# Laying out the operands of the mode products block by block in a Fourier neural operator kernel

## The diff under test

The layouts are made one block of 8 modes at a time, with the same number of elements in all: per block, three VectorE instructions and one of ScalarE, each a quarter as long in elements. Blocks 0 to 4 are laid out first (on VectorE, the two spreads of the pointwise weight go between block 0 and block 1). From then on VectorE lays out block g + 5 ahead of `product(g)`, and ScalarE lays it out behind `take_block(g)`. TensorE waits per block in place of per half; an operand quarter is written again once block g - 8 is filled; SyncE counts 8 layouts per chunk in place of 2.

```diff
@@ -365,17 +365,17 @@
             return mix_base(l)[g % 3] + (g % 3 == 0) + g // 3 + 1
-        def lay_x(tile, half):
-
-            return tile.rearrange("p (b m) -> p m b", m=MODES)[:, half * 32:(half + 1) * 32]
-
-        def laid_x(tile, h):
-
-            return tile.rearrange("p (m h b) -> p h m b", h=2, b=B)[:, h]
-
-        def lay_w(tile, half):
-
-            return tile.rearrange("p (o m) -> p m o", m=MODES)[:, half * 32:(half + 1) * 32]
+        def lay_x(tile, g):
+
+            return tile.rearrange("p (b m) -> p m b", m=MODES)[:, g % 8 * 8:(g % 8 + 1) * 8]
+
+        def laid_x(tile, h, g):
+
+            return tile.rearrange("p (m h b) -> p h m b", h=2, b=B)[:, h, g % 4 * 8:(g % 4 + 1) * 8]
+
+        def lay_w(tile, g):
+
+            return tile.rearrange("p (o m) -> p m o", m=MODES)[:, g % 8 * 8:(g % 8 + 1) * 8]
         def laid_w(tile, which):
@@ -644,7 +644,7 @@
                     if c + 2 < CH:
                         for laid in (x0_laid, w_laid):
-                            sp.wait_ge(laid, l * HALVES + 2 * (c + 1))
+                            sp.wait_ge(laid, l * BLOCKS + 8 * (c + 1))
                         load(c + 2)
                     store(c)
@@ -930,13 +930,13 @@
                     at = half % 2
                     if half < 2:
                         pe.wait_ge(pw_spread, 2 * l + half + 1)
-                    for laid in (x0_laid, w_laid):
-                        pe.wait_ge(laid, l * HALVES + half + 1)
                     x = xs2[at].rearrange("p (k m n) -> p k m n", k=4, m=8)
                     w = ws[at].rearrange("p (k m n) -> p k m n", k=4, m=8)
                     for k in range(4):
                         g = 4 * half + k
                         slot = g % 3
+                        for laid in (x0_laid, w_laid):
+                            pe.wait_ge(laid, l * BLOCKS + g + 1)
                         pe.wait_ge(freed[slot], block_fills(l, g) - 1)
                         for m in range(8):
                             mm = pe.matmul(ps[slot][:, m * P:(m + 1) * P], x[:, k, m], w[:, k, m], start=True, stop=True)
@@ -1213,22 +1213,17 @@
                     src = pwm[0:C, 0:C].unsqueeze(1).to_broadcast([C, 32, C])
                     dve.tensor_scalar(laid_w(ws[at], 1)[0:C], src, 2.0, None, ALU.mult).then_inc(pw_spread, 1)
-                def staged(half):
-
-                    c = half // 2
-                    if half % 2 == 0:
+                def lay_block(g):
+
+                    c, at = g // 8, g // 4 % 2
+                    if g % 8 == 0:
                         dve.wait_ge(x1_in[c % 2], 2 * 16 * (l * (CH // 2) + c // 2 + 1))
-                    if half >= 2:
-                        g = 4 * (half - 2) + 3
-                        dve.wait_ge(filled[g % 3], block_fills(l, g))
-
-                def lay_x0(half):
-
-                    staged(half)
-                    src = lay_x(xst[half // 2 % 2], half % 2)
-                    dve.tensor_copy(laid_x(xs2[half % 2], 0), src)
-                    dve.tensor_copy(laid_x(xs2[half % 2], 1)[C:P], src[0:C])
-                    dve.tensor_scalar(laid_x(xs2[half % 2], 1)[0:C], src[C:P], -1.0, None, ALU.mult).then_inc(x0_laid, 1)
+                    if g >= 8:
+                        dve.wait_ge(filled[(g - 8) % 3], block_fills(l, g - 8))
+                    src = lay_x(xst[c % 2], g)
+                    dve.tensor_copy(laid_x(xs2[at], 0, g), src)
+                    dve.tensor_copy(laid_x(xs2[at], 1, g)[C:P], src[0:C])
+                    dve.tensor_scalar(laid_x(xs2[at], 1, g)[0:C], src[C:P], -1.0, None, ALU.mult).then_inc(x0_laid, 1)
                 def product(g):
@@ -1249,15 +1244,15 @@
                         dve.tensor_tensor(mm0[:, (k - 1) * C:k * C], m0[:, k * C:(k + 1) * C],
                                           m0[:, kx * C:(kx + 1) * C], ALU.mult).then_inc(sums_chain, 1)
-                lay_x0(0)
+                lay_block(0)
                 spread(0)
                 spread(1)
-                for half in range(HALVES):
-                    if half + 1 < HALVES:
-                        lay_x0(half + 1)
-                    for g in range(max(4 * half - 1, 0), 4 * half + 3):
-                        product(g)
-                product(BLOCKS - 1)
+                for g in range(1, 5):
+                    lay_block(g)
+                for g in range(BLOCKS):
+                    if g + 5 < BLOCKS:
+                        lay_block(g + 5)
+                    product(g)
                 def link(ins):
                     chain[0] = chain[0] + 1
@@ -1558,15 +1553,15 @@
             def run_mix(l):
                 act.wait_ge(arena_free, l + 1)
-                def lay_w0(half):
-
-                    c = half // 2
-                    if half % 2 == 0:
+                def lay_block(g):
+
+                    c = g // 8
+                    if g % 8 == 0:
                         act.wait_ge(w_in[c % 2], 16 * (l * (CH // 2) + c // 2 + 1))
-                    if half >= 2:
-                        g = 4 * (half - 2) + 3
-                        act.wait_ge(filled[g % 3], block_fills(l, g))
-                    act.copy(laid_w(ws[half % 2], 0), lay_w(wst[c % 2], half % 2)).then_inc(w_laid, 1)
+                    if g >= 8:
+                        act.wait_ge(filled[(g - 8) % 3], block_fills(l, g - 8))
+                    to = laid_w(ws[g // 4 % 2], 0)[:, g % 4 * 8:(g % 4 + 1) * 8]
+                    act.copy(to, lay_w(wst[c % 2], g)).then_inc(w_laid, 1)
                 def take_block(g):
@@ -1582,13 +1577,12 @@
                         act.wait_ge(added_up, l * BLOCKS // 2 + (g - 4) // 2 + 1)
                     act.activation(sqr[g % 4].rearrange("p (m o) -> p m o", m=8), v, ACT.Square).then_inc(m_taken, 1)
-                lay_w0(0)
-                for half in range(HALVES):
-                    if half + 1 < HALVES:
-                        lay_w0(half + 1)
-                    for g in range(max(4 * half - 1, 0), 4 * half + 3):
-                        take_block(g)
-                take_block(BLOCKS - 1)
+                for g in range(5):
+                    lay_block(g)
+                for g in range(BLOCKS):
+                    take_block(g)
+                    if g + 5 < BLOCKS:
+                        lay_block(g + 5)
                 act.wait_ge(root, 2 * l + 1)
                 act.activation(mom[:, 5:6], mom[:, 4:5], ACT.Sqrt).then_inc(root, 1)
```

## The program it belongs to

```python
def _spectral_conv(h, w1, w2):
    xf = jnp.fft.rfft2(h)
    top = jnp.einsum('bixy,ioxy->boxy', xf[:, :, :M1, :M2], w1)
    bot = jnp.einsum('bixy,ioxy->boxy', xf[:, :, -M1:, :M2], w2)
    of = jnp.zeros(xf.shape, dtype=xf.dtype)
    of = of.at[:, :, :M1, :M2].set(top)
    of = of.at[:, :, -M1:, :M2].set(bot)
    return jnp.fft.irfft2(of, s=(h.shape[-2], h.shape[-1]))
...
for l in range(LAYERS):          # 4 layers, 64 channels
    sc = _spectral_conv(h, w1r[l] + 1j * w1i[l], w2r[l] + 1j * w2i[l])
    pw = jnp.einsum('bihw,oi->bohw', h, pw_w[l]) + pw_b[l][None, :, None, None]
    y = sc + pw
    # batch norm over (batch, height, width), gamma, beta
    h = jax.nn.gelu(y, approximate=False)
```

## The kernel as it stood

| what | value |
|---|---|
| median time of 3 runs | 5241.04 us (5238.87 to 5241.41) |
| profiled execution: its own time, its span | 5241.59 us, 5239.7 us |
| TensorE (PE) matmul busy | 4657.1 us, 89% |
| VectorE (DVE), ScalarE (ACT) busy | 2254.5 us (43%), 1971.6 us (38%) |
| weight layouts, ACT L1569, 64 of 128x2048 | 291.0 us, mean 4553 ns |
| mode products, PE L942 | 569.5 us |
| second layer's mode stage: first layout to last store issued | 1451.70 to about 1678 us |
| mean granted clock of TensorE | 0.911 |

### Its profile

How to read it: one execution, slowest core, us unless ns; L and a number is a source line. 1 busy time by engine, 2 the same in 40 slices (tenths; PEclk the granted TensorE clock), 3 DMA queues, 4 the chain that set the end, 5 groups by cost and what they waited for, 6 DMA issues and landing times.

```text
span 5239.7 us, 128303 instructions
## 1 busy us (share of the span) xinstructions
PE 4657.1 (89%) x51573; PEld 3306.9 (63%) x51573; DVE 2254.5 (43%) x3081; ACT 1971.6 (38%) x2017; POOL 34.3 (1%) x44
## 2 busy tenths in 40 slices
PE   4777999999777999999687999999678999996877
PEld 2266777777655777777566777777565555554853
DVE  3065333333265444444365333333364233334647
ACT  0265232333264333333264333323364555554320
POOL 0000000000000000000000000000000000000100
PEclk7587899999888999999788999999788999998778
DMA  4674467666675778887784888888773333332420
GB/s 89 160 223 136 121 164 164 152 160 164 146 230 172 224 229 227 232 236 235 178 239 159 220 230 233 237 233 231 190 223 132 113 110 119 112 113 52 84 47 8
DMA packets 751611, 881.22 MB, mean 168 GB/s; under 512 B 391395, under 2 KB 592355, under 8 KB 742731
## 3 DMA queue, kind: packets, MB, share of 16 engines
q1 hardware_dynamic: 751499, 879.63, 61.5%
HBM read 428.67 MB, written 348.05 MB: 148 GB/s over the span
## 4 chain that ended last, share of the span: by engine, by line
PE 76%; ACT 6%; DVE 6%; DMA 5%; SPq 3%; issue 3%; POOL 0%; DVEq 0%; ACTq 0%; POOLq 0%
PE ps L736 12%; PE ps L804 11%; PE ps L798 7%; PE ps L837 7%; PE ps L819 7%; PE ps L825 7%; PE ps L942 6%; PE ps L774 5%; PE ps L844 4%; ACT ws L1569 3%; PE ps L792 3%; DMA wst<-w_modes 2%; PE ps L852 2%; PE ps L924 2%; SPq L606 2%
## 5 line engine op out<-in xcount | busy, mean ns | idle before, releaser
L1522 ACT ACTIVATE hh<-ps,mom 128x1024 f32<-128x1024 f32 x512 | 597.1, 1203 | 549.7 <-PE ps L804 541.2
L804 PEld LDWEIGHTS ps<-con,gt 64*128 64x128 f32 x8192 | 509.2, 191 | 417.6 <-issue 389.6
L1129 DVE COPY d<-ps 128x512 f32<-128x512 f32 x392 | 269.1, 687 | 1110.4 <-PE ps L825 924.5
L942 PEld LDWEIGHTS ps<-ws,xs 128*128 128x128 f32 x4096 | 545.9, 218 | 213.6 <-issue 213.6
L1505 ACT COPY d<-ps 128x1024 f32<-128x1024 f32 x98 | 185.9, 1897 | 1287.0 <-PE ps L837 1287.0
L942 PE MATMUL ps<-ws,xs 128*128 128x128 f32 x4096 | 569.5, 305 | 81.1 <-ACT ws L1569 81.1
L804 PE MATMUL ps<-con,gt 64*128 64x128 f32 x8192 | 608.9, 289 | 0.7 <-DVE gt L1142 0.7
L825 PEld LDWEIGHTS ps<-ht 128*64 128x64 f32 x12288 | 425.1, 138 | 221.7 <-issue 221.7
L837 PE MATMUL ps<-con,d1t 128*128 128x64 f32 x3136 | 387.3, 284 | 83.4 <-DMA d1t<-d 83.4
L837 PEld LDWEIGHTS ps<-con,d1t 128*128 128x128 f32 x3136 | 373.8, 199 | 91.9 <-issue 84.0
L825 PE MATMUL ps<-ht 128*64 128x64 f32 x12288 | 424.0, 222 | 0.0
(11 more groups left out here) (183 smaller groups left out, 4701.9 us busy)
## 6 DMA issues: line engine op xcount, KB each, us to landing
h_d<-hh SPq DMA_DIRECT2D x384, 512.0 KB, 6.2
hp<-h_d SPq DMA_DIRECT2D x384, 512.0 KB, 4.9
d1t<-d SPq DMA_DIRECT2D x1568, 64.0 KB
xst<-a_d SPq DMA_DIRECT2D x64, 1024.0 KB, 15.4
wst<-w_modes SPq DMA_DIRECT2D x32, 2048.0 KB, 20.4
m_d<-mo SPq DMA_DIRECT2D x64, 1024.0 KB, 5.8
mt<-m_d SPq DMA_DIRECT2D x128, 512.0 KB, 4.8
a_d<-d SPq DMA_DIRECT2D x384, 128.0 KB, 3.5
```

The lines of the kernel that those rows point to most:

```text
L804: mm = pe.matmul(o[:, t * 512 + i * P:t * 512 + (i + 1) * P], gt[r, (4 * k + i) * P:(4 * k + i + 1) * P], ew_m[r, :], start=False, stop=(i ...
L942: mm = pe.matmul(ps[slot][:, m * P:(m + 1) * P], x[:, k, m], w[:, k, m], start=True, stop=True)
L1522: act.activation(hh[:, cols], o[:, :], ACT.Gelu, bias=shift_v, scale=scale_v).then_inc(freed[slot], 1)
```

## Expected

Engines would allow about 22.5 us per chunk, loads 21.6 us with less comfort; it estimated 23.5 us, 4.6 less. That gave 129 us, plus 14 us for first layouts: 5241 - 143 = 5098 us, range 5055 to 5160.

## On the chip

Change in run time: -4.4%.

The changed kernel takes 5008.42 us (median of 3 runs, 5005.6 to 5015.65), against 5241.04 us before: a ratio of 0.9557 with a 95% interval of [0.954, 0.9574], 233 us less. The profiled execution of the changed kernel has a span of 5003.8 us.

A forecast was written before the change was run, and what follows sets the result against it.

The forecast's parts named there:

- blocks that were finished late: Mode-product stages: no engine full in a 28.1 us chunk; finished blocks stay untaken, so TensorE with three PSUM slots stops.
- ScalarE's 4.7 us layout in the chain of waits: Mode-product stages: ScalarE's 4.73 us half-chunk copy holds up evictions; cut in four, the wait is at most about 1.2 us.
- 18 more VectorE instructions per chunk: VectorE in the mode-product stages: eighteen more instructions cost at most 4.2 us per chunk, to 22.6 us.
- TensorE needs 22.2 us per chunk: TensorE in the mode-product stages: stays near 22.2 us per chunk, less by an unsized amount if steadier supply raises the clock.
- the loads, with staging buffers given back later: DMA in the mode-product stages: 21.6 us of work per chunk, buffers returned about three blocks later; 23.5 us per chunk estimated.
- The sum: Four mode-product stages: 4.6 us less over some seven chunks each, 129 us, plus 14 us from first layouts: 143 us.
- the starts: Start of each of four stages: first layout falls from 4.7 us to 1.2, 14 us in all.
- the other side, 5260 us: Mode-product stages: exposed loads and eighteen extra VectorE instructions make chunks 28.8 us, about 5260 us; slower by over 0.2%: chance 0.04.

## Review

### Why the prediction was right in its direction and wrong in its size

The main cause: before the change VectorE's queue held three layout instructions, together 6.7 us, ahead of four products in a row. A product (`mz`) frees its block's PSUM tile, of which TensorE has three, and TensorE's next sums need it too. So once per half chunk TensorE stood still for about 3 us at those sums, and mostly restarted at a lower granted clock. One half of the kernel before (start, length, engine, line, idle time before):

```profile
1565.37 4.77 ACT L1569 COPY ws<-wst 128x2048 f32<-128x2048 f32 x1 [0.58 <-PE ps L942]
1565.43 2.53 DVE L1229 COPY xs<-xst 128x2048 f32<-128x2048 f32 x1
...
1567.97 2.29 DVE L1230 COPY xs<-xst 64x2048 f32<-64x2048 f32 x1
...
1570.28 1.90 DVE L1231 TENSOR_SCALAR xs<-xst 64x2048 f32<-64x2048 f32 x1
...
1572.21 1.89 DVE L1243 TENSOR_TENSOR mz<-ps,mo 128x512 f32<-128x512 f32 x3
...
1573.05 1.07 PE L924 MATMUL ps<-sqr,con 128*32 128x512 f32 x2 [2.94 <-DVE mz L1243]
```

The change puts one block's layouts (1.8 us) between two products. With VectorE's layouts alone taken back to half a chunk at once, the kernel took 5159.8 us, of a gain of 233 us only 89; with those same long instructions kept, but one ahead of each of three products, it took 4968.2 us, 268 us below the kernel before on its chip. Only the queue order of VectorE differs between these two. Whether more PSUM tiles, or sums placed later in TensorE's queue, would have closed the same gap was not tried: the sums and the next block wait for the same product.

- **That the stage was bound by no engine but by blocks that were finished late, with three tiles in flight: right.** The chunk of eight blocks fell from 28.1 to 20.2 us, and TensorE's longest wait for a product from 3.0 to 0.4 us.
- **That ScalarE's 4.7 us layout in the chain of waits was what held TensorE up: wrong, and the step that failed for the cause.** With ScalarE's layout put back whole and only VectorE's in blocks the kernel took 5044.1 us, 205 us below the kernel before on its chip; with only ScalarE's in blocks 5159.8, 89 us below. In the rows above the two engines start together, and ScalarE's copy of 4.77 us with two blocks taken behind it ends when VectorE's 6.7 us do, at 1572.2 us. Where two queues are late together, a chain shows only one of them. The chain of before names ScalarE's copy in this half and in most; in the halves at 1525.8, 1595.0 and 1611.7 us it names VectorE's layouts, and the prediction rested on one half alone. The two single gains, 205 and 89 us, add up to 294, more than the joint 233: each change also takes a part of what the other one does. A part of the 205 us is ScalarE's after all, since its copy fell from 4.72 to 3.83 us (medians) once VectorE's were cut.
- **That 18 more VectorE instructions per chunk cost up to 4.2 us: the first mis-sized term of the sum.** VectorE's busy time per chunk rose from 18.45 to 19.7 us, by 1.3. The bound took a whole 128x64 ScalarE copy, 0.233 us, as the fixed cost. The shortest 128x512 layout on VectorE took 0.578 us and the shortest 128x2048 one 1.893 us, so an added instruction costs (4 x 0.578 - 1.893) / 3 = 0.14 us, or 2.5 us for 18. The Trainium skill, "VectorE: DVE Perf Modes", section on the TRN2 errata, has a measured fixed term of about 150 cycles at 0.96 GHz, an estimate of 0.16 us; 0.14 us here is close to it. A part of the added cost came back besides, since the long layouts of before were drawn out by running beside ScalarE's (below).
- **That TensorE needs 22.2 us per chunk, "less if a steadier supply raises the clock": the second mis-sized term.** It was named and given no number. The granted clock in these chunks went from 0.87 to 1.00, and TensorE's busy time from 22.2 to 19.2 us. The two levels behind the mean are 1.2 and 2.4 GHz: in the kernel before the granted clock was 1.00 from 1538 to 1542 us, TensorE then idled for 2.9 us, and in the sums from 1544.97 to 1546.90 us it was 0.51. Of the 13 halves of the second layer's stage that began after such an idle time, 8 began with sums of 1.9 us, the others with sums of 1.06 to 1.5 us, for what took 1.06 us later in the half. The Trainium skill, "TensorE: Matmul & The Clock Gate", section on HAM oscillation, describes a TensorE that idles between bursts and begins each at the low clock; the trace agrees with that in those 8 of 13. The run with the short instructions in the old places, which idles longest (3.5 us before the sums), has the lowest clock, 0.83, and 30.7 us per chunk.
- **That the loads, with staging buffers given back later, would hold a chunk near 23.5 us: wrong.** In the changed kernel's chunks between 1416 and 1477 us the queues moved 302 to 307 GB/s at a share of 1.00 to 1.02, and no engine waited for a load. The reckoning of 21.6 us of DMA work per chunk was itself too high, since 20.2 us sufficed. There is little room below it: with one VectorE copy per block left out ScalarE waited for weights four times, 11.7 us, in 76 us, and with VectorE's long instructions spread twice, 2.9 us.
- **The sum.** It had 4.6 us per chunk over 28 chunks and 14 us for the starts, 143 us. The chunks gave about 8 us each: 28 x 8 = 224 us, and the whole stages 242. The starts were sized about right: TensorE's first wait for a weight layout fell by 2.8 us in each stage, 11 us in all. The new floor was VectorE at 20.2 us, not 23.5: with one of its copies per block left out, two chunks took 38.2 us, 19.1 each, with TensorE busy throughout.
- **That time could be lost on the other side, 5260 us, by exposed loads and dearer instructions: not what happened,** though the price of the instructions alone is real. Short instructions put in a row in the old places, with no interleaving, took 5285.0 us against 5249.2, at a granted clock of 0.83 in its chunks against 0.87.

### What to carry to other kernels

Look at what stands in an engine's queue ahead of the instruction that frees a buffer, on every engine of the loop and not only on the one that the chain of waits names. With n tiles in flight, no run of other work in that queue should be longer than the consumer can bridge with them; that is argued from three tiles, the number was not varied. Spreading such work cost nothing here, while cutting it costs a fixed time per piece, so spread whole instructions first: with VectorE's left whole and spread (and ScalarE's cut) the gain was 268 us, with both cut 233. And when a gap in TensorE's work is closed, count the clock too: here it was 3 of the 8 us per chunk.

### What the runs showed of the hardware that was not expected

Two strided layouts that start together slow each other. In the kernel before, ScalarE's 128x2048 copy had a median of 4.72 us and VectorE's first one 2.52 us, where both began within 0.1 us of each other. With VectorE's layouts cut, ScalarE's whole copy took 3.83 us (median); with ScalarE's cut, VectorE's took 2.00 us. The loads are not the reason: ScalarE's copy was the shorter one at the higher DMA share, 0.96 to 0.98 against 0.77. At the start of the second layer's stage VectorE's began 2.5 us after ScalarE's, and both ran at the short times although they overlapped:

```profile
1451.70 7.37 ACT L1569 COPY ws<-wst 128x2048 f32<-128x2048 f32 x2 [23.14 <-DMA wst<-w_modes]
1454.23 1.90 DVE L1229 COPY xs<-xst 128x2048 f32<-128x2048 f32 x1
```

The Trainium skill, "SBUF — State Buffer", section on who interferes with whom, has ScalarE never waiting on another engine and VectorE sharing a port pair with GpSimd alone; GpSimd has nothing to do in these chunks, so here the measurement decides against it. Whether it is the stride, the place in memory or the common start was not tried.
